# The last block of a four-layer graph network: its row sums and cells computed for one half of its nodes, then for the other

### Which function is being tuned?

```python
def _L3_gnn_ref(h, node_adj, edge_adj, W_gat, a_gat, ...):
    ...
    A_node = node_adj - jnp.diag(d_node)
    node_support = jnp.concatenate([(A_node > 0).astype(h.dtype) @ h, (A_node < 0).astype(h.dtype) @ h], axis=1)
    edge_output = gru_cell(node_support, h, w_ih_e, w_hh_e, b_ih_e, b_hh_e)
    edge_support = gat(h, A_node, A_edge, W_gat, a_gat)      # softmax(scores) * A_edge @ (h W)
    node_output = gru_cell(edge_support, h, w_ih_n, w_hh_n, b_ih_n, b_hh_n)
    return d_edge[:, None] * edge_output + d_node[:, None] * node_output

def gru_cell(x, h, w_ih, w_hh, b_ih, b_hh):
    ...                                    # r, z: sigmoids of sums of gates
    n = jnp.tanh(inn + r * hn)
    return (1.0 - z) * n + z * h
```

### What was edited?

In the last block the plain sums are made for nodes 0 to 255 in one bank and for nodes 256 to 511 in another, with matmuls of 256 columns. Each half is copied whole and multiplied over all 128 partitions, without cross and fold. The node cell runs once for each half. The fold of the last mask sums moves ahead of the seventh block's d6. The result is added up as d/2 (1+tz) h - d/2 (tz-1) n, the term in h before n is there, one operation for each tile with the diagonal as a scalar. The last block is stored in two parts.

```diff
+        LAST_A = (2, 1)
+        U_LAST = [PS[:, bank, 0:G3] for bank in (0, 3)]
+        HALVES = (slice(0, IT // 2), slice(IT // 2, IT))
...
-            store(NB - 1)
+            store(RT - IT, RT - IT // 2)
+            store(RT - IT // 2, RT)
...
+            def half_products(k, h):
+                n = 2 * PER + k
+                _, b, u, slot = uses[n]
+                j = k % UN
+                cols = slice(h * BLK // 2, (h + 1) * BLK // 2)
...
+                for q in range(UC):
+                    half = slice(D * (q % 2), D * (q % 2) + D)
+                    ins = pe.matmul(PS[half, LAST_A[h], cols], H3[:, u * UC + q, :], ring[:, slot, q, cols],
+                                    start=j == 0 and q < 2, stop=j == UN - 1 and q >= UC - 2)
...
+            def half_attended(h):
+                pe.wait_ge(half_saved, h + 1)
+                pe.wait_ge(t_ready, NB - 1 + h)
+                for k in range(IT // 2):
+                    it = h * IT // 2 + k
+                    pe.matmul(U_LAST[k], saved[:, 0, it * P:(it + 1) * P], v2_sb[:], start=True, stop=True)\
+                        .then_inc(value_gates, 1)
...
             def last_block(b):
                 k = b * UN
                 pe.wait_ge(rows_folded, b)
-                plain_products(k)
+                half_products(k, 0)
+                half_products(k + 1, 0)
                 gates_above(b - 1)
                 attended_gates(b - 1)
                 mask_products(k)
-                plain_products(k + 1)
+                half_products(k + 2, 0)
                 mask_products(k + 1)
+                half_products(k + 3, 0)
                 mask_products(k + 2)
                 pe.wait_ge(t_ready, b)
                 turn_h3(b, 0)
                 mask_products(k + 3)
                 hidden_gates(b)
                 gates_above(b)
-                plain_products(k + 2)
-                plain_products(k + 3)
-                attended_gates(b)
+                half_attended(0)
+                for j in range(UN):
+                    half_products(k + j, 1)
+                half_attended(1)
...
+            def save_half(h):
+                act.wait_ge(sums_a, NB + h)
+                cols = slice(h * BLK // 2, (h + 1) * BLK // 2)
+                nc.scalar.copy(saved[:, 0, cols], PS[:, LAST_A[h], cols]).then_inc(half_saved, 1)
...
                 a1(NB - 1, G4, IT)
+                a2_half(0)
                 act.wait_ge(edge_pn_ready, 1)
-                nc.scalar.activation(NN[:, 0], PN[:, 0], ACT.Tanh).then_inc(edge_n_ready, 1)
-                save_a(NB - 1)
-                a2(NB - 1, U4, IT)
-                a3(NB - 1, IT)
-                act.wait_ge(pn_ready, NB)
-                nc.scalar.activation(NN[:, 1], PN[:, 1], ACT.Tanh).then_inc(n_ready, 1)
+                nc.scalar.activation(last[:, 0, 2], last[:, 0, 1], ACT.Tanh).then_inc(edge_n_ready, 1)
+                a3_half(0)
+                save_half(1)
+                a4_half(0)
+                a2_half(1)
+                a3_half(1)
+                a4_half(1)
...
-            def finish_cell(k, t):
-                dve.tensor_tensor(OO[:, k], H3[:, t, :], NN[:, k], ALU.subtract)
-                dve.drain()
-                dve.scalar_tensor_tensor(OO[:, k], TH[:, k, :, D:2 * D], 1.0, OO[:, k], ALU.add, ALU.mult)
-                dve.drain()
-                dve.scalar_tensor_tensor(RH[:, k], OO[:, k], 0.5, NN[:, k], ALU.mult, ALU.add)
-                dve.drain()
-                dve.tensor_tensor(RH[:, k], RH[:, k], last_dim(dN[:, t], IT, D), ALU.mult)
-                dve.drain()
-                return dve.tensor_tensor(X[:, t, :], X[:, t, :], RH[:, k], ALU.add)
+            def half_diagonal(t):
+                dve.tensor_scalar(half_d[:, 0, :], dN[:, t], 0.5, None, ALU.mult)
+                dve.tensor_scalar(half_d[:, 1, :], dN[:, t], -0.5, None, ALU.mult)
+
+            def add_scaled(c, s, k):
+                dve.drain()
+                for it in range(s.start, s.stop):
+                    ins = dve.scalar_tensor_tensor(X[:, RT - IT + it, :], last[:, c, 3, it, :], half_d[:, k, it:it + 1],
+                                                   X[:, RT - IT + it, :], ALU.mult, ALU.add)
+                return ins
+
+            def add_h(c, s):
+                dve.scalar_tensor_tensor(last[:, c, 3, s], TH[:, c, s, D:2 * D], 1.0, H3[:, RT - IT:RT, :][:, s], ALU.add, ALU.mult)
+                add_scaled(c, s, 0)
+
+            def add_n(c, s):
+                dve.drain()
+                dve.scalar_tensor_tensor(last[:, c, 3, s], TH[:, c, s, D:2 * D], -1.0, last[:, c, 2, s], ALU.add, ALU.mult)
+                return add_scaled(c, s, 1)
...
+            def finish_half(h):
+                dve.wait_ge(n_ready, NB + h)
+                add_n(1, HALVES[h]).then_inc(out_ready, IT // 2)
...
                         if j == 2:
                             if b == NB - 1:
                                 d5(b - 1, t, IT)
-                            d6(t, IT)
+                            else:
+                                d6(t, IT)
                 v, t = NB - 1, slice((NB - 1) * IT, NB * IT)
+                every = slice(0, IT)
                 fold_masks(v)
+                half_diagonal(t)
+                d6(slice((v - 1) * IT, v * IT), IT)
                 d1(v, t, G4, IT)
                 d2(v, t, IT)
                 last_edge(t)
-                fold_rows(v)
-                d3(v, G4, IT, False)
-                last_node(v, t)
+                add_h(0, every)
+                node_half(0)
+                candidates_half(0)
+                add_h(1, HALVES[0])
+                dve.wait_ge(edge_n_ready, 1)
+                add_n(0, every)
+                node_half(1)
+                finish_half(0)
+                candidates_half(1)
+                add_h(1, HALVES[1])
+                finish_half(1)
```

More of the change, by code:

```diff
@@ L127, in gnn_stack @@
         low = H2.rearrange("p (k t) d -> p k t d", k=4)
+        last = H2.rearrange("p (c k t) d -> p c k t d", c=2, k=4)
         H3HL = sb("H3HL", [P, RT, 2 * D], F32R)
@@ L131, in gnn_stack @@
         saved = sb("saved", [P, 4, BLK])
+        half_d = sb("half_d", [P, 2, IT])
         tally4 = sb("tally4", [P, 4, BLK], BF16)
@@ L184, in gnn_stack @@
         sums_a = sem("sums_a")
+        half_saved = sem("half_saved")
         acc_saved = sem("acc_saved")
@@ L298, in clear_diag, with store @@
                 ins.then_inc(diag_cleared, 1)
-            def store(b):
-                pool.wait_ge(out_ready, (b + 1) * IT)
-                pool.dma_start(out[:, b * IT:(b + 1) * IT, :], X[:, b * IT:(b + 1) * IT, :]).then_inc(stored, 16)
+            def store(lo, hi):
+                pool.wait_ge(out_ready, hi)
+                pool.dma_start(out[:, lo:hi, :], X[:, lo:hi, :]).then_inc(stored, 16)
             clear_diag(0)
@@ L308, in _ @@
                 if b > 0:
-                    store(b - 1)
-            store(NB - 1)
-            pool.wait_ge(stored, 16 * NB)
+                    store((b - 1) * IT, b * IT)
+            store(RT - IT, RT - IT // 2)
+            store(RT - IT // 2, RT)
+            pool.wait_ge(stored, 16 * (NB + 1))
         @block.tensor
@@ L504, in pass2 @@
                 last_block(NB - 1)
+            def half_products(k, h):
[3 more added lines that the diff above has]
+                cols = slice(h * BLK // 2, (h + 1) * BLK // 2)
+                wait_unit(pe, n)
+                if u == diag_unit(b):
+                    pe.wait_ge(diag_cleared, b + 1)
+                for q in range(UC):
+                    half = slice(D * (q % 2), D * (q % 2) + D)
+                    ins = pe.matmul(PS[half, LAST_A[h], cols], H3[:, u * UC + q, :], ring[:, slot, q, cols],
+                                    start=j == 0 and q < 2, stop=j == UN - 1 and q >= UC - 2)
+                if j == UN - 1:
+                    ins.then_inc(sums_a, 1)
+            def half_attended(h):
[5 more added lines that the diff above has]
+                        .then_inc(value_gates, 1)
             def last_block(b):
@@ L655, in save_a, with a2_half, a3_half, a4_half @@
                 cross(0, ACC_A, rows_crossed)
+            def save_half(h):
+                act.wait_ge(sums_a, NB + h)
+                cols = slice(h * BLK // 2, (h + 1) * BLK // 2)
+                nc.scalar.copy(saved[:, 0, cols], PS[:, LAST_A[h], cols]).then_inc(half_saved, 1)
+            def a2_half(h):
+                if h == 0:
+                    act.wait_ge(p_ready, NB)
+                for k in range(IT // 2):
+                    it = h * IT // 2 + k
+                    act.wait_ge(value_gates, NB + it)
+                    ins = nc.scalar.activation(T1[:, it, :], U_LAST[k], ACT.Copy, scale=pr[:, it, 0:1])
+                ins.then_inc(t_ready, 1)
+            def a3_half(h):
+                act.wait_ge(g_ready, NB + h)
```

(63 more changed lines are left out.)

### What does the profiler show before the change?

One profiled execution on the slowest core, in us unless ns is written; L12 is line 12 of the kernel. 1 busy time (PEld: TensorE's weight loads), 2 busy tenths in 40 slices (PEclk: granted clock), 3 DMA queues, 4 the chain that ended last, 5 costly groups with the idle time before them and its releaser, 6 DMA issues.

```text
span 603.5 us, 6483 instructions
## 1 busy us (share of the span) xinstructions
PE 567.5 (94%) x2282; PEld 250.0 (41%) x2282; DVE 394.6 (65%) x778; ACT 221.9 (37%) x348; POOL 19.8 (3%) x46
## 2 busy tenths in 40 slices
PE   0899999999999999999979999999999999999982
PEld 0344434444344443344325433445445445444530
DVE  5699999970579652466983034647676876867673
ACT  5999569494993810000000000033132221313222
POOL 0000000000000000000000000000010201011000
PEclk9999999999999999999979999999999999999987
DMA  8999897989993009999489995488898989886000
GB/s 331 427 364 409 336 385 293 380 344 376 371 430 160 1 1 370 428 429 419 160 310 429 428 430 219 167 305 343 312 340 314 346 319 343 329 296 264 1 9 9
DMA packets 13526, 179.97 MB, mean 298 GB/s; under 512 B 1584, under 2 KB 1712, under 8 KB 2864
## 3 DMA queue, kind: packets, MB, share of 16 engines
q1 hardware_dynamic: 13104, 178.45, 74.9%
q0 software_dynamic: 384, 1.05, 0.5%
HBM read 178.44 MB, written 1.05 MB: 297 GB/s over the span
## 4 chain that ended last, share of the span: by engine, by line
PE 75%; DVE 15%; ACT 5%; DMA 2%; issue 1%; DVEq 1%; POOL 0%; ACTq 0%; SPq 0%
PE PS L367 26%; PE PS L464 19%; PE PS L406 11%; PE PS L477 10%; DVE tally L790 8%; ACT H_buf L593 3%; PE PS L355 2%; DMA ring<-in_at 2%; PE PS L437 2%; ACT pos L604 1%; PE PS L444 1%; PE PS L324 1%; PE PS L327 1%; PE PS L452 1%; DVE tally L788 1%
## 5 line engine op out<-in xcount | busy, mean ns | idle before, releaser
L367 PE MATMUL PS<-ring,H_buf 128*128 128x512 f32 x512 | 225.7, 600 | 16.6 <-ACT H_buf L593 16.6
L367 PEld LDWEIGHTS PS<-ring,H_buf 128*128 128x128 f32 x512 | 97.4, 192 | 138.6 <-issue 136.2
L790 DVE SCALAR_TENSOR_TENSOR tally<-ring,tally 128x2048 bf16<-128x2048 f32 x56 | 128.4, 2292 | 4.5
L604 ACT ACTIVATE pos<-ring 128x2048 fp32r<-128x2048 f32 x64 | 122.3, 1911 | 5.1
L464 PE MATMUL PS<-ring,H_buf 128*64 128x512 f32 x512 | 118.6, 606 | 0.5 <-issue 0.5
L889 DVE TENSOR_SCALAR pos<-ring 128x1024 fp32r<-128x1024 f32 x128 | 81.7, 689 | 14.9 <-PE PS L477 11.3
L406 PE MATMUL PS<-ring,H_buf 128*64 128x512 f32 x384 | 87.0, 609 | 4.1 <-DMA ring<-in_at 4.1
L477 PE MATMUL PS<-pos,H3HL 128*128 128x512 f32 x256 | 67.7, 406 | 0.0
L464 PEld LDWEIGHTS PS<-ring,H_buf 128*64 128x64 f32 x512 | 34.4, 138 | 68.0 <-issue 67.9
L477 PEld LDWEIGHTS PS<-pos,H3HL 128*128 128x128 f32 x256 | 45.4, 188 | 23.1 <-issue 13.1
L609 ACT COPY saved<-PS 128x512 f32<-128x512 f32 x16 | 9.3, 580 | 115.3 <-PE PS L367 67.0
(11 more groups left out here) (121 smaller groups left out, 327.3 us busy)
## 6 DMA issues: line engine op xcount, KB each, us to landing
ring<-in_at SPq DMA_DIRECT2D x83, 2048.0 KB, 9.5
ring<-in_at SPq DMA_DIRECT2D x4, 512.0 KB, 7.5
out<-X POOLq DMA_DIRECT2D x8, 128.0 KB, 4.9
W<-in_weights SPq DMA_DIRECT2D x1, 980.0 KB, 14.4
X<-in_x SPq DMA_DIRECT2D x1, 768.0 KB, 6.0
X<-in_x SPq DMA_DIRECT2D x1, 256.0 KB, 3.6
T<-in_biases SPq DMA_DIRECT2D x1, 225.0 KB, 15.0
```

Of the source, the lines that this page charges most:

```text
L367: ins = pe.matmul(PS[:, bank, :], H_buf[:, u * UC + q, (0, D)[k - 1]:(2 * D, 3 * D)[k - 1]], ring[:, slot, q, :], start=first and q == 0, ...
L604: nc.scalar.activation(pos[:, 0:4, :], ring[:, uses[n][3], h * 4:h * 4 + 4, :], ACT.Sign, accum_out=sgn_col[:, 2 * n + h:2 * n + h + 1]).t ...
L790: ins = dve.scalar_tensor_tensor(tally4[:], A, 0.0, tally4[:], ALU.is_gt, ALU.add)
```

### How fast was the old version?

| | |
|---|---|
| time, median of 3 runs | 605.57 us |
| the profiled execution: its own time | 605.66 us |
| its span | 603.5 us |
| mean granted TensorE clock | 0.985 |
| busy: PE, DVE, ACT, POOL | 567.5, 394.6, 221.9, 19.8 us |
| chain that ended last, share of the span | PE 75%, DVE 15%, ACT 5%, DMA 2% |

### What was predicted before the run?

The prediction took VectorE's masks to bound the kernel up to about 577 us, then one chain to set the end. Savings of 2.1 + 1.5 + 3 = 6.6 us, less 0.4, gave 599.2 us, range 597.2 to 602.0.

### Did it help?

Change in run time: +0.69%.

| | before | after |
|---|---|---|
| time, median | 605.57 us | 609.23 us |
| ratio, 95% interval | | 1.0069 [1.0051, 1.0087] |
| the profiled execution: time, span | 605.66, 603.5 us | 609.28, 607.3 us |
| mean granted TensorE clock | 0.985 | 0.994 |
| first product of the last block | 559.57 us | 569.46 us |

One of the five executions of the kernel before took 752.52 us and is not in the ratio. The kernel became slower by 0.7%, where 599.2 us was forecast. The last block did become shorter: from its first product to the end of the span 603.5 - 559.57 = 43.9 us before, 607.3 - 569.46 = 37.8 us after. But it begins 9.9 us later, although the `tally` matmuls in the first block of the last pass start at 393.21 us before and 393.27 after. The loss therefore lies in the seven blocks between. So the change does not act on the last 45 us only.

The account below looks back on a forecast made before the run.

Parts of the forecast that it names:

- Behind that one chain sets the end: Last block, after about 577 us: one chain in three parts sets the end; savings 2.1 + 1.5 + 3 us, less 0.4.
- TensorE waits for VectorE's masks up to 577 us: Before the end chain: VectorE makes the last masks up to about 577 us and TensorE waits on it.
- The fold of the last mask sums ahead of the seventh block's d6: Last block, ahead of gates_above: folding before d6 starts gates_above at 578.9 instead of 581.0 us, 2.1 us won.
- The clock term: Sums behind the gates: without the idle time TensorE's clock stays up, 7.2 us against 8.74, 1.5 us won.
- Half-width matmuls cost half: Sums behind the gates: four half units should take as long as two whole ones, 7.2 us.
- The rival: Half units: 256-column matmuls cost as much as 512, bound by weight loads; 14.3 us more, about 613 us; no separate chance.
- The tail: Last product to last addition, 9.3 us before: 5.8 us, perhaps 0.5 more for additions in the way; about 3 saved.
- the half of the attended gates put in front of the products: Last block, a cost set against the savings: 0.4 us.
- within 2% of the kernel before: Whole kernel's time: chance 0.96, with 0.02 each for faster or slower by over 2%.

### Why was the prediction wrong?

The main cause of the slowdown is one line's place on ScalarE. The change moved the copy of the turned H3 (`save_hT`) behind the crossing of the row sums, in the loop over all blocks. The crossing waits for a block's last plain product, so the copy waits too, and the hidden gates that TensorE runs next wait for the copy: seven waits of 1.33 us, 9.3 us in the trace, and seven blocks 1.40 us longer each, 9.8 us. With that copy put back ahead in the first seven blocks the kernel took 598.84 us instead of 609.23. The kernel before with that order alone took 614.56 us beside 605.70. The change acts on eight blocks, and not on the last 45 us only.

- **"Behind that one chain sets the end", and only there does the change act: this step failed.** The prediction summed the last block's terms and took the seven blocks ahead for unchanged. Its sum has no term for the moved copy, though the diff has the line and the loop runs over eight blocks. The hidden gates come directly behind the last plain unit, so nothing could hide three copies, 0.37 + 0.36 + 0.38 us, and the times from one to the next. ScalarE idled for 5.94 us at the wait for the row sums, and for all but the first 0.3 us of them the turned H3 was ready. The Trainium skill, page "PSUM — Partial Sum Buffer", section "Engine vs sequencer instructions", calls ScalarE's queue strict FIFO, and the trace agrees.
- **TensorE waits for VectorE's masks up to 577 us: misread, though no term of the sum rests on it.** In the kernel before TensorE was busy without a gap from 560 to 578.6 us; its only waits in the last block were 2.38 us ahead of `gates_above` and 1.74 ahead of the attended gates.
- **The fold of the last mask sums ahead of the seventh block's d6 (the operations that end that block's cells), 2.1 us: right.** The start of `gates_above` was reckoned as 577.1 + 1.7 us, which is 578.8 and not 578.9, and no more is wrong with it. Idle time ahead of `gates_above` went from 2.38 to 0.24 us. With the copy early and the old order of fold and d6 put back, the kernel took 600.86 us and not 598.84, 2.0 us more.
- **The clock term, 1.5 us: right in size in the profiles, its reason not shown.** The products behind the gates took 8.74 us before and 7.13 after. The mean granted clock of the 5 us behind the idle time was 0.66 before: it was 0.50 from 583 to 585 us, the lower of the two levels (1.2 GHz, where the upper is 2.4), and 1.00 again from 586. After, it was 1.00 throughout. The prediction put the fall down to the idle time ahead. With 2.26 us of idle time put back, in the kernel with halves, the clock stayed at 1.00 and the products at 7.13 us. With 2.38 us in the kernel before with the late copy they took 8.8 us. So idle time of about this length does not settle it alone, and the cause of the fall stays open.
- **Half-width matmuls cost half: right.** Four half units took 7.13 us, two whole ones at full clock 7.09. The rival, in which they cost as much as whole ones and the time is 613 us, is out; the measured time lies between the forecast and its figure, but for another reason.
- **The tail, about 3 us saved: right in size, put together otherwise.** From the last product to the last addition 9.3 us before, 6.1 after, where 5.8 + 0.5 was reckoned; the edge's additions were in the way for 0.45 us. The sum put two tanh, some 1.0 us, end to end with 3 us of VectorE. In the trace the tanh took 0.42 and 0.31 us beside VectorE's work, which alone took 3.8 us without a gap. The two errors nearly cancel. From the last addition to the end of the span it was 3.5 us in both kernels. Against the gain stands the half of the attended gates put in front of the products, 0.85 us (589.75 to 590.60) and not 0.4.

The prediction's terms come to 6.6 - 0.4 = 6.2 us, which from 605.57 gives 599.4 us and not the 599.2 put down. In the profiles the last block became 43.9 - 37.8 = 6.1 us shorter, and by the medians the kernel with the copy repaired was 605.70 - 598.84 = 6.9 us faster. The change as it stands is that gain of 6.1 less the 9.9 us by which the last block begins later. That the time stayed within 2% of the kernel before, as forecast, is luck: it did so with the other sign, by a loss that the prediction had no term for.

### What carries over to other kernels?

Where a diff touches a loop that runs over all blocks, price each moved line in a block of the steady state before the block that it is meant for: here 1.4 us seven times was more than the 6.1 us that the last block had won. For each engine ask of a moved instruction what now stands ahead of it, what that waits for, and who needs the moved one next; a copy that is ready early goes ahead of one that waits for the block's last product. And the waits of the engine that bounds the kernel, listed by releaser, find such a loss in one row.

### What did the runs show of the hardware?

- A wait can cost more than its idle time: in the first seven blocks TensorE idled for 1.33 us at a time, and a block took 1.40 us longer (27.36 against 25.96 us from one block's gates to the next). The seven waits left the granted clock at full: it was 1.00 in every stretch read from 400 to 590 us of the changed kernel.
- The clock fell behind 2.38 us of idle time in the profiles of the kernel before (a mean of 0.66 in the 5 us behind it) and did not behind 2.26 us in the kernel with halves (1.00). What decides between them stays open.
- Matmuls of 256 columns with a weight load of 64 columns each ran at 7.13 / 64 = 111 ns, those of 512 columns at 7.09 / 32 = 222 ns; the number of loads doubled and cost nothing.
- On VectorE an operation on 256 elements took 0.42 us and on 128 elements 0.29. One on 64 elements with a scalar for each partition lasted 0.28 us, but two in a row took 0.48 and four 0.87, as the next began 0.20 us after the one before. Cutting work into single tiles is cheaper in a row than the length of one operation says. The Trainium skill, page "VectorE: DVE Perf Modes", section "The TRN2 errata — SBUF-src ops pay a fixed extra latency per instruction", gives (N + 151) / 0.96 ns for a float32 tensor_tensor; for 256 elements that is an estimate of 424 ns by that page, and the trace agrees with 426 ns.
